# A four-layer graph network on one core: bias and mean sums on VectorE, an earlier first projection, and norm sums by accumulating DMA

**Profile.** One profiled execution on the slowest core, in us unless ns is written; L12 is line 12 of the kernel. 1 busy time (PEld: TensorE's weight loads), 2 busy tenths in 40 slices (PEclk: granted clock), 3 DMA queues, 4 the chain that ended last, 5 costly groups with the idle time before them and its releaser, 6 DMA issues.

```text
span 2402.2 us, 42488 instructions
## 1 busy us (share of the span) xinstructions
PE 2335.2 (97%) x18193; PEld 1478.7 (62%) x18193; DVE 1818.6 (76%) x2246; ACT 773.8 (32%) x1879; POOL 170.9 (7%) x202
## 2 busy tenths in 40 slices
PE   8998999999999999999999999999999999999998
PEld 6665699999999984433333333333333444587786
DVE  6888488889899989799999999999999611122323
ACT  4666511222223332013333312333322311233333
POOL 0000000000000000000000000123210210000000
PEclk9999999999999999999999999999999999999999
DMA  8999400111110113203444434455644642111221
GB/s 257 314 318 288 133 33 19 36 37 32 41 32 33 49 57 92 95 30 79 94 96 99 90 85 95 112 124 128 146 116 85 224 143 83 53 53 53 71 87 61
DMA packets 157630, 244.72 MB, mean 102 GB/s; under 512 B 84944, under 2 KB 87432, under 8 KB 157059
## 3 DMA queue, kind: packets, MB, share of 16 engines
q1 hardware_dynamic: 118819, 151.30, 21.1%
q0 software_dynamic: 12800, 64.76, 12.3%
q10 hardware_dynamic: 25824, 25.96, 3.4%
HBM read 131.65 MB, written 48.13 MB: 75 GB/s over the span
## 4 chain that ended last, share of the span: by engine, by line
PE 37%; DVE 13%; DMA 3%; issue 2%; ACT 1%; POOL 0%; SPq 0%; ACTq 0%; POOLq 0%; DVEq 0%; PEldq 0%
PE a_acc L1434 17%; DVE a_wgt L1334 11%; PE a_acc L1489 9%; PE a_acc L1476 4%; PE a_pz L1489 3%; PE a_pz L1459 3%; DMA a_w_nb<-a_wgt 2%; DVE a_turned L1314 1%; ACT a_wgt L1561 1%; DMA a_rho_b<-rho 1%; PE a_acc L1428 0%; POOL a_rstd L1508 0%; PE a_acc L1449 0%; DMA shared<-x 0%; DMA l_zres<-z 0%
## 5 line engine op out<-in xcount | busy, mean ns | idle before, releaser
L1434 PE MATMUL a_acc<-a_wgt,hbuf 128*32 128x416 f32 x9384 | 834.2, 515 | 18.1 <-DVE a_wgt L1334 17.8
L1434 PEld LDWEIGHTS a_acc<-a_wgt,hbuf 128*32 128x32 f32 x9384 | 297.6, 110 | 552.0 <-issue 462.2
L1085 PE MATMUL a_acc<-hbuf,a_wgt 128*128 128x129 f32 x5408 | 604.2, 275 | 2.0 <-DVE a_wgt L1052 2.0
L1085 PEld LDWEIGHTS a_acc<-hbuf,a_wgt 128*128 128x128 f32 x5408 | 604.0, 192 | 2.4 <-DVE a_wgt L1052 2.4
L1052 DVE SCALAR_TENSOR_TENSOR a_wgt<-shared,f_qj,adjT 128x512 f32<-128x512 f32 (+1 forms) x728 | 504.8, 710 | 59.1 <-PE a_acc L1085 4.8
L1334 DVE SCALAR_TENSOR_TENSOR a_wgt<-shared,f_qj,adjT 128x1664 f32<-128x1664 f32 x208 | 393.5, 1941 | 16.7 <-PE a_acc L1434 6.7
L1334 DVE SCALAR_TENSOR_TENSOR a_wgt<-a_rho_b,f_qj,adjT 128x1664 f32<-128x1664 f32 x208 | 391.9, 1940 | 15.9 <-ACT a_wgt L1561 8.6
L1489 PE MATMUL a_acc<-l_parts,l_cols 128*128 128x512 f32 x1040 | 255.2, 394 | 4.8 <-DVE shared L1388 1.9
L1489 PEld LDWEIGHTS a_acc<-l_parts,l_cols 128*128 128x128 f32 x1040 | 194.4, 187 | 53.9 <-issue 4.1
L1561 ACT ACTIVATE a_wgt<-a_wgt,f_Bj 128x1664 f32<-128x1664 f32 x60 | 101.0, 1684 | 308.1 <-DVE a_wgt L1334 198.1
L1647 ACT CAST l_cols<-adjT 128x512 fp32r<-128x512 uint8 (+1 forms) x208 | 112.2, 541 | 206.0 <-PE a_acc L1489 107.4
(11 more groups left out here) (203 smaller groups left out, 1719.9 us busy)
## 6 DMA issues: line engine op xcount, KB each, us to landing
a_w_nb<-a_wgt POOLq DMA_DIRECT2D x60, 832.0 KB, 6.3
shared<-in_adj_dram SPq DMA_DIRECT2D x25, 556.0 KB
l_rest<-in_adj_dram SPq DMA_DIRECT2D x25, 556.0 KB
l_rest<-in_adj_dram SPq DMA_DIRECT2D x25, 551.5 KB
shared<-x SPq DMA_DIRECT2D x39, 256.0 KB, 2.7
x<-l_x POOLq DMA_DIRECT2D x26, 256.0 KB, 4.0
a_xin<-x ACTq DMA_DIRECT2D x26, 256.0 KB, 2.7
x<-a_xin ACTq DMA_DIRECT2D x26, 256.0 KB, 2.0
```

What stands on the lines that cost most here:

```text
L1085: last = nc.tensor.matmul(bank[m][:, (i - i0) * (d + 1):(i - i0 + 1) * (d + 1)], wgt[n % W][:, i * P:(i + 1) * P], h[:, j, head, :], start ...
L1434: last = nc.tensor.matmul(acc[u % 2][k][32 * g:32 * g + 32, :].rearrange("p (t c) -> p t c", c=32), weights[k], streams[:, :, 32 * g:32 * ...
```

**Starting point.**

| | before |
|---|---|
| median of 3 runs (lowest, highest) | 2404.63 us (2400.9, 2405.35) |
| profiled execution: its own time, its span | 2404.05 us, 2402.2 us |
| TensorE, VectorE, ScalarE, GpSimd busy | 97%, 76%, 32%, 7% |
| L1434, second attention's products | 834.2 us busy, 18.1 us idle before |
| L1334, its weight tiles on VectorE | 1941 and 1940 ns each, 416 of them |
| accumulating DMA of the denominators | x60, 832.0 KB each, 6.3 us to landing |

**Reference program.**

```python
x = LN(x + relu(x @ w_self.T + s[:, None] * w_neigh.sum(1)))     # layer 0, s = adj @ x[:, 0]
x = LN(x + elu(attention(x, adj, W, a)))                         # layer 1, 4 heads of 128
x = LN(x + attention(x, adj, W_lin, attn_w))                     # layer 2, 8 heads of 64
# layer 3: agg = (adj @ x) / max(deg, 1)
out = concat([x @ W_self + b_self, agg @ W_nb + b_nb]) @ W_comb + b_comb
x = LN(x + relu(out))
```

**Modification.** The bias of a fold and the mean of h are each summed over four chunks by VectorE into one 128 x 512 tile, and one product with a matrix of ones sums that over partitions. In layer 0 `project0` runs two tiles ahead (three x buffers), the first row product of the next tile comes between the norm and the scaling, and GpSimd clears the padding rows. In the second attention the sum x + attention of a first-half tile is made by an accumulating DMA into one of three buffers, its norm is split in `variance` and `scale_tile`, and the denominator steps move by one. In the second projection the tile steps of layer 1 are spread over four steps instead of three.

```diff
+    def sum_bias(self, dve):
+        nc, terms = self.nc, self.bias_terms
...
+        nc.vector.tensor_scalar(terms, self.comb[:, 0, :], self.bcol[:, 0:1], None, ALU.mult).then_inc(self.bias_summed, 1)
+        for c in range(1, K):
+            dve.wait_ge(self.bias_summed, c)
+            nc.vector.scalar_tensor_tensor(out=terms, in0=self.comb[:, c, :], scalar=self.bcol[:, c:c + 1], in1=terms,
+                                           op0=ALU.mult, op1=ALU.add).then_inc(self.bias_summed, 1)
     def bias_product(self, pe):
+        pe.wait_ge(self.bias_summed, K)
         pe.wait_ge(self.fold_read, K - 1)
-        for c in range(K):
-            last = self.nc.tensor.matmul(self.banks[K % 2][:], self.bcol[:, c:c + 1].to_broadcast([P, P]), self.comb[:, c, :],
-                                         start=(c == 0), stop=(c == K - 1))
-        last.then_inc(self.bias_done, 1)
+        self.nc.tensor.matmul(self.banks[K % 2][:], self.ones[:], self.bias_terms, start=True,
+                              stop=True).then_inc(self.bias_done, 1)
...
+            def clear_rows(k):
+                pool.wait_ge(sum_done, NPART * (T - 2) + k + 1)
+                pool.wait_ge(conv_done, NPART * (T - 2) + k + 1)
+                pool.wait_ge(last_pad, k + 1)
+                nc.gpsimd.memset(rows[k][96:P, :], 0).then_inc(last_pad, 1)
...
+            project0(1)
+            transpose0(2, 2)
             for t in range(T):
                 transpose1(t, t % 2)
-                if exists(t + 1):
-                    project0(t + 1)
                 if exists(t + 2):
-                    transpose0(t + 2, t % 2)
+                    project0(t + 2)
+                if exists(t + 3):
+                    transpose0(t + 3, t % 3)
                 project1(t)
...
-            pe.wait_ge(xsum_ready, 1)
+            pe.wait_ge(mean_summed, K)
             for half, bank in enumerate((p_h, p_h2)):
-                for k in range(K):
-                    last = nc.tensor.matmul(bank[:, 0:D // 2], xsum[:, k:k + 1].to_broadcast([P, P]), w1[half][:, k, :],
-                                            start=(k == 0), stop=(k == K - 1))
+                lo = half * (D // 2 + 2 * H)
+                last = nc.tensor.matmul(bank[:, 0:D // 2], ones[:], mean_terms[:, lo:lo + D // 2], start=True, stop=True)
...
-            turned1(0)
             turned0(2)
-            for t in range(1, T):
-                root(t)
+            for t in range(T):
+                if exists(t + 2):
+                    convert(t + 2, t % 2, 0)
                 if exists(t + 1):
-                    convert(t + 1, (t + 1) % 2, 0)
-                projected(t - 1)
+                    root(t + 1)
+                if t > 0:
+                    projected(t - 1)
                 turned1(t)
...
-                if t == T - 2:
-                    dve.wait_ge(sum_done, NPART * t + k + 1)
-                    dve.wait_ge(conv_done, NPART * t + k + 1)
-                    nc.vector.memset(rows[k][96:P, :], 0).then_inc(last_pad, 1)
...
                 norm(t, t % 2)
+                if exists(t + 1):
+                    sums(t + 1, (t + 1) % 2, 0)
                 scale(t, t % 2)
...
                 if exists(t + 1):
-                    for k in range(NPART):
+                    for k in range(1, NPART):
                         sums(t + 1, (t + 1) % 2, k)
...
             nc.vector.tensor_tensor(h[:, :, 0, :], h[:, :, 0, :], F1.Bj[:, :, 0:1].to_broadcast([P, T, d + 1]), ALU.mult)
+            F.sum_bias(dve)
+            dve.wait_ge(xsum_ready, 1)
+            nc.vector.tensor_scalar(mean_terms, w1x[:, 0, :], xsum[:, 0:1], None, ALU.mult).then_inc(mean_summed, 1)
...
-            n = AT1[-1] + (t - 1) // 3
+            n = AT1[-1] + (t - 1) // 4
...
-    SUMMED = [1, 5, 9, 13, 17]
+    SUMMED = [2, 6, 10, 14, 18]
...
-                    for k in first_half_tiles(u):
-                        if j == 11 + 5 * (k % 3):
-                            dve.wait_ge(ln_in[k % 2], 32 * (k // 2) + 32)
-                            nc.vector.tensor_tensor(xx[k % 2][:], xx[k % 2][:], xa[k % 2][:], ALU.add).then_inc(r_ready, 1)
...
+            def residual(k):
+                pool.wait_ge(ln_in[k % 3], 16 * (k // 3) + 16)
+                pool.dma_start(xx[k % 3], att_t[k], accum_op=ALU.add).then_inc(r_in[k % 3], 16)
...
                 for i in range(1, 4):
+                    for k in tiles[i - 1:i]:
+                        residual(k)
                     add_scaled(u, i)
...
-                    for k in tiles[0:1] if i == 3 else tiles[1:] if i == 4 else []:
-                        norm(k)
+                    if i == 0 and u > H + 1 and len(first_half_tiles(u - 1)) == 3:
+                        scale_tile(first_half_tiles(u - 1)[2])
+                    if i == 3 and tiles:
+                        variance(tiles[0])
+                    if i == 4 and tiles:
+                        scale_tile(tiles[0])
+                        for k in tiles[1:]:
+                            variance(k)
+                            if k == tiles[1]:
+                                scale_tile(k)
```

More of the change, by code:

```diff
@@ L100, in sem @@
             return new_sem(tag + name)
-        self.Bj, self.qj, self.rho = sb("Bj", [P, T, H]), sb("qj", [P, T, H]), sb("rho", [P, H, T])
+        self.factors = sb("factors", [P, 3, T * H])
+        self.Bj, self.qj = [self.factors[:, i, :].rearrange("p (t h) -> p t h", h=H) for i in range(2)]
+        self.rho = self.factors[:, 2, :].rearrange("p (h t) -> p h t", h=H)
         self.smax, self.smax_all = sb("smax", [P, H]), sb("smax_all", [P, H])
@@ L151, with __init__ @@
 class Fold:
-    def __init__(self, nc, tag, new_sem, w, mat, vec, half, bias_from, scr, ident, src, comb, trans, stage, bcol, bias, banks):
+    def __init__(self, nc, tag, new_sem, w, mat, vec, half, bias_from, scr, ident, src, comb, trans, stage, bcol, bias, banks,
+                 ones, bias_terms):
         self.nc, self.w, self.mat, self.vec, self.half, self.scr, self.ident = nc, w, mat, vec, half, scr, ident
@@ L266, in layer0_block @@
         nrow = shared[:, PARTS[0][1]:PARTS[0][1] + D]
-        xin = [sb(f"xin{i}", [P, D]) for i in range(2)]
+        xin = [sb(f"xin{i}", [P, D]) for i in range(2)] + [hmean[:]]
         rows8 = [sb(f"rows8_{i}", [P, NP], U8) for i in range(2)]
@@ L297, in layer0_block @@
                  tiled(rest[:, 0:K * D]), tiled(rest[:, K * D:2 * K * D]), [w0[:, k, :] for k in range(K)],
-                 [rows8[i][:, 0:4 * D].bitcast(F32) for i in range(2)], bcol[:], rest[:, 2 * K * D:2 * K * D + D], p_w)
+                 [rows8[i][:, 0:4 * D].bitcast(F32) for i in range(2)], bcol[:], rest[:, 2 * K * D:2 * K * D + D], p_w,
+                 ones, xin[0][:])
+        mean_terms = rest[:, 2 * K * D + D + P:2 * K * D + 2 * D + P + 2 * H]
         w2_out_buf = [xT[:].rearrange("p k c -> p (k c)"), x1T[:].rearrange("p k c -> p (k c)"), x1[0][:], x1[1][:]]
@@ L311, in layer0_block @@
         x1_stored = [sem(f"x1_stored{i}") for i in range(2)]
-        xsum_ready, hmean_done, rstd_ready = sem("xsum_ready"), sem("hmean_done"), sem("rstd_ready")
+        xsum_ready, mean_summed, hmean_done, rstd_ready = (
+            sem("xsum_ready"), sem("mean_summed"), sem("hmean_done"), sem("rstd_ready"))
         ones_set, consts, ident_chain = sem("ones_set"), sem("consts"), sem("ident_chain")
-        rows_in, x_in = [sem(f"rows_in{i}") for i in range(NPART)], [sem(f"x_in{i}") for i in range(2)]
+        rows_in, x_in = [sem(f"rows_in{i}") for i in range(NPART)], [sem(f"x_in{i}") for i in range(3)]
         wself_in, wneigh_in, w1_in, acol_in = sem("wself_in"), sem("wneigh_in"), sem("w1_in"), sem("acol_in")
@@ L375, in _ @@
             features(1, 1)
+            features(2, 2)
             for t in range(1, T):
@@ L378, in _ @@
                     load_rows(t, k)
-                if exists(t + 1):
-                    features(t + 1, (t + 1) % 2)
+                    if t == T - 2 and k == 0:
+                        features(T - 1, (T - 1) % 3)
+                if t + 2 < T - 1:
+                    features(t + 2, (t + 2) % 3)
                 columns(t - 1, (t - 1) % 2)
@@ L416, in late, with clear_x @@
                 pool.dma_start(x1_t[t], x1[b][:]).then_inc(x1_stored[b], 16)
+            def clear_x():
+                pool.wait_ge(res_done, T - 3)
+                pool.wait_ge(ones_set, 1)
+                nc.gpsimd.memset(xin[(T - 1) % 3][96:P, :], 0.0).then_inc(last_pad, 1)
+            def clear_rows(k):
[3 more added lines that the diff above has]
+                nc.gpsimd.memset(rows[k][96:P, :], 0).then_inc(last_pad, 1)
             for t in range(T):
+                if t == T - 4:
+                    clear_x()
+                if t == T - 3:
+                    clear_rows(0)
                 late(t, t % 2)
+                if t == T - 3:
+                    clear_rows(1)
+                    clear_rows(2)
                 if t == 4:
@@ L733, in _ @@
```

(40 more changed lines are left out.)

48 lines of the change are left out of this document (23 added, 25 removed).

**Outcome.** The edit saved 0.73% of the run time.

| | before | after |
|---|---|---|
| median (lowest to highest, 4 runs each) | 2404.38 us (2400.9 to 2405.35) | 2385.86 us (2382.5 to 2390.15) |
| ratio, 95% interval | | 0.9927 [0.9907, 0.9946] |
| profiled execution: its own time, its span | 2404.05 us, 2402.2 us | 2387.4 us, 2385.6 us |

The kernel is 18.5 us faster. Its time is 5.9 us above the forecast of 2380 us and lies inside the range. First the page after: the busy times hardly move (the products of the second attention were 834.2 us before), but the idle time ahead of those products falls from 18.1 to 9.0 us.

The account below looks back on a forecast made before the run. Each stretch is bound differently: in layer 0 TensorE works 8.04 us per tile and VectorE needs about 8.09; in the second attention TensorE is full. 6 + 3 + 5 + 11 = 25 us, so 2380 us, between 2371 and 2394.

Parts of the forecast that it names:

- the hidden root: Layer 0: first row product ahead of the reciprocal hides ScalarE's square root, about 0.25 us for some 23 tiles, 6 us.
- the pads: End of layer 0: three pad clears leave VectorE, 3.8 us at most; GpSimd's clears still gate the last loads, counted 3.
- Bias and mean sums: Two folds' biases and the mean of h: one product instead of four, 2.7 us saved each, 8 in all, counted 5.
- the term for the mean's product: Mean of h: its products stream as many columns as a bias's, so an estimated 2.7 us saved.
- late work on VectorE: VectorE's sums come after its scaling of h and may arrive late, so 5 us counted of 8.
- Second attention: Nine units, 15.7 us over undisturbed ones: norm adds go to a DMA, ScalarE's root wait behind the scaling; 11 us counted.
- The way to a slower kernel: Second attention: 13 residual transfers delay denominator sums 1.9 us each, 25 us in all; about 2415 us; slower 0.05.

**Why the prediction was right in sum and wrong in its terms.**

The kernel became faster because TensorE, 97% busy in both profiles, lost waits in three stages, layer 0 (-8.4 us), the second attention (-6.9) and the second projection (-5.8), and three products of a bias chain in the fold (-2.3). Against that stand +1.3 in the first attention and +5.3 in layer 3, whose code is untouched. Undone one at a time, by ratio to the kernel before, layer 0's loop costs 8.4 us, the norms 5.0, the four steps 4.8 and the sums nothing (-0.7). The main cause is layer 0's loop: it alone, put back, takes the time from 0.9927 of before to 0.9962, the only one of the four whose interval is clear of the whole change's. The forecast of 25 us against 18.5 measured is right in sign, by terms that erred both ways, and that the time came this near is partly luck: a gain of 5.2 to 5.8 us that the forecast left out made up for most of what it had too high in the sums and the second attention.

**Layer 0, 9 us forecast (6 for the hidden root, 3 for the pads), 7.1 to 7.7 found.** The mechanism was right: neither VectorE nor TensorE waits in the steady loop any more. The size per tile was not: 0.54 us instead of 0.25. I took VectorE without its wait as the bound, 8.09 us, and TensorE's own work as 8.04, the period less the idle. Without the idle, TensorE's sequence takes 7.82: the next group starts 0.16 us before the modelled end of the last, and the transposes take 0.60 instead of 0.66 us. An idle of 0.32 us so cost 0.54. VectorE's 8.09 us were no fixed cost either: the reciprocal now starts at 104.21 us together with the read of the moved row product's sum, and its tile fits into 7.82 us too. The loop was put back only as a whole (layer 0 then took 281.70 us), so no run says how much of the gain is the hidden root and how much the projection that runs two tiles ahead. From the transposes of tile 0 to those of tile 23 the walk shortened from 193.9 to 182.7 us, 11.2. Two things at the ends, not in the forecast, took part of it back. The projection moved ahead delays the first tile's transposes by 4.6 us (33.12 to 37.70), and its return at the end was all but eaten up by a stop at tile 24: from the transposes of tile 23 to the last projection 24.2 us became 23.4. There ScalarE turned tile 24 only after the root of tile 25, which waits for the last rows from memory. With that order turned at this one tile, the stop fell from 5.55 to 1.98 us and layer 0 became 4.2 us shorter. The gain of moving the pads off VectorE was not measured by itself.

**Bias and mean sums, 5 us forecast, 2.3 found.** The products did shrink (3.6 to 1.1 us for a bias), but I counted TensorE's time where TensorE doesn't set the end. After layer 0 it was done 5.3 us sooner and the next stage began 1.3 sooner, no more than scatter. Stores of the second projection's transposed matrix end this stage: the mean's product comes behind its transposes, and of the bias's gain half was lost because VectorE added the bias only behind its sums for the mean, at 267.18 us with the product done at 265.64. So the term for the mean's product, 2.7 us in the forecast, lay on no path at all, and late work on VectorE, for which the forecast took off 3, cost about half of the bias's. Then TensorE, idle 5.95 us instead of 1.96, began the first attention at a granted clock of 0.72 instead of 1.00, a mix of its two levels, 1.2 and 2.4 GHz, and that stage took 1.3 us longer: the gain was given back. The two kernels with the chains took 604.86 us for this stage, the six with the sums 606.2 to 607.8. Only the fold between the second projection and the second attention kept its 2.3 us. With the chains put back the whole kernel took 0.9924 of before against 0.9927, no difference that this measurement can tell. The Trainium skill, "TensorE: Matmul & The Clock Gate", Part 1, says that the throttled state is the default and that activity releases it; the trace agrees, with 0.72 in the first 6 us after the longer idle and 1.00 after the shorter one.

**Second attention, 11 of 15.7 us forecast, 6.9 found.** The mechanism was right: ScalarE's scaling no longer stands behind GpSimd's root (the inverse deviation of a row's norm, one element per row), and TensorE's waits in these units fell from 10.9 to 4.7 us. The share was mis-sized, because the 15.7 us were not one cost: 13.7 of them lay in the five units that hold norms, and 10.9 of these in two. The tenth unit, 5.9 us over an undisturbed one of 52.2, held a wait for the first root, 7.5 us after a change of GpSimd's code; that is now hidden, and the unit takes 52.7. The fourteenth, 5.0 us over, was to shrink as well, but it still takes 56.4. The wait only moved from ScalarE to GpSimd's own queue: the root, 7.58 us before, lasts 14.23 us there, and the denominators' transfer, behind it in that queue, lands late, so that TensorE waits 2.7 us. With the root behind that transfer this unit took 52.2 us, so the place of the root is its cause. But the kernel gained nothing (0.9945 of before), as the first root, with the code change ahead of it, then came late in the tenth unit, and the tenth and eleventh together lost 5.2 us.

What makes this root slow can be read in part from the trace: of the 13 roots of this kernel, the twelve that ran beside VectorE's weight tiles all end 0.4 to 0.5 us after a weight tile began or ended, that of 14.23 us after eight such changes, others of 0.7 to 2.2 us after one. The Trainium skill, "SBUF — State Buffer", in "SBUF: two separate sides", says that VectorE and GpSimd share one port pair as an exclusive lock, which the holder keeps for its whole instruction; the trace agrees in that roots get through only between two VectorE instructions, but 14.23 us is seven of them (1.94 us each), so by that rule a root was passed over several times here. Which roots are long goes with where in a tile they start: in the six kernels with the new norms all ten that started 1.0 to 1.6 us into a weight tile took 6.4 to 14.4 us, and of 63 that started earlier or later 62 took 2.24 us at most. Where the root of the fourteenth unit happened to start 0.14 us into a tile, in the kernel with the chains put back, it took 2.23 us and the unit 53.5. Why that decides it is not shown, and no run took VectorE's tiles away.

On the code change, the Trainium skill, "GPSIMD Engine Reference", "2.1 Instruction dispatch", gives about 6 us for the first call after a load, without an instruction in the profile; the trace agrees in kind, with GpSimd idle for 7.2 us before its first root, before and after; the measured 7.2 us count.

**Four steps instead of three in the second projection, priced at nothing, 5.2 to 5.8 us found.** This was left out of the sum altogether, and it is the third largest gain. Three steps in a row made VectorE wait up to 2.4 us for ScalarE, with TensorE's next operand behind it in VectorE's order; TensorE's waits there fell from 5.5 to 1.3 us, and with them the stage from 109.2 to 103.4 us; most of it came back (108.5 us) with the three steps. The waits of that stage in the trace of before, 5.5 us on one pair of lines, would have given the term.

**The way to a slower kernel, residual transfers that delay the denominators by 1.9 us each, did not come about.** Their median landing went from 6.3 to 6.6 us, and the stage became shorter. Their longest went from 12.2 to 8.7 us. A transfer of 11.73 us beside a residual one, in the kernel with the root behind the transfer, doesn't show the mechanism either, since the kernel before had such long ones without any residual transfer.

**Open: layer 3, +5.3 us in the profile of after.** It runs unchanged code, and took 327.3 to 332.6 us over the eight profiles, so this part of the difference may be no more than scatter. What differs lies at the end. The last group of products waits 3.50 us instead of 1.93, for a step of VectorE that itself waits up to 2.1 us for a load (0.4 before). The group then takes 14.78 us instead of 12.34, with a granted clock of 0.50 from 2360 to 2365 us, and what follows it takes 9.6 us instead of 8.3. Over the seven changed kernels the wait is 1.6 to 3.5 us, and only one more has the slower products. No run tests what makes these loads late.

**What to carry to other kernels.**

Price a change stage by stage from the waits of the engine that sets the end, and look for waits on one pair of lines in every stage that the change touches (here 5.5 us in the second projection), whatever the change is named after. Work taken from TensorE just before a handover between stages is only worth what the last store and the clock leave of it: 5.3 us at the end of layer 0 became none here. When an in-order queue is relieved of a wait, look at what now stands behind that wait in the next queue, and at the last iterations, where the order that is right in the steady state waits for data that come late.

**What the runs showed of the hardware.**

- A GpSimd operation on one element per row took 0.55 to 4.5 us in most cases, 6.4 to 7.7 in some, and 14.2 to 14.4 in four of the eight profiles, there beside weight tiles that VectorE ran without a gap (17 in 31.68 us in the kernel after). In the kernel after, the twelve of 13 that ran beside weight tiles ended 0.4 to 0.5 us after a tile began or ended. In the six kernels with the new norms all ten that started 1.0 to 1.6 us into a tile were long (6.4 to 14.4 us), and one of the 63 others (7.5 us). ScalarE's use of the result of 14.23 us began at 1739.76 us and the transfer behind it at 1739.69, where it ended, so its length is real.
- The first such operation of the second attention came 7.5 us after a change of GpSimd's code, with GpSimd idle meanwhile; hidden or not, this went with one unit's length (52.7 or 58.1 us).
- An idle of TensorE of 5.95 us at the start of a stage went with a granted clock of 0.72 over the next 6 us, one of 1.96 us with 1.00; 5.55 us of idle in layer 0 went with a projection of 5.42 us instead of 3.77 (a granted clock of 0.53 instead of 1.00 in the window from 233 to 238 us).
- An accumulating DMA of 832 KB took 6.0 us at least from issue to landing and 6.3 to 6.6 in the median, but up to 12.2 us in the kernel before and 8.7 in the kernel after.
